# A paired BitLinear feed-forward kernel: left blocks made two pairs ahead, and one cast moved to the next pair

## The diff under test

All steps of a pair's left operand move one pair earlier: hp, sums, high and low halves of pair i + 2 are made in pair i (in pair i, they were those of i + 1), and SP turns both parts of pair i + 1 as the first thing in pair i. Inside a pair, DVE's `scale_h` moves from the front to behind the first chunk of act_h, and ACT's two `pair_high` to before and behind the last two gelus. The squares and rms of a tile are likewise made earlier, and in pairs the scale_tok load falls into even i. DVE's cast of ScalarE's rounded q (L898) moves from the end of a pair to the begin of the next, and SP turns that q there, ahead of the loads; the q of the pair's other group is turned behind them.

Cut to the loops over pairs (the loop before them makes pairs 0 and 1 in the same way):

```diff
 # SP
-                if n == 2 and t + 2 < NT:
+                if n == (0 if paired(g) else 2) and t + 2 < NT:
                     load_scale(t + 2)
...
             for i in range(NP):
                 g = W0 + 2 * i
                 if i + 1 < NP:
                     turn_pair(i + 1, 0)
-                else:
-                    turn_h(W1)
+                    turn_pair(i + 1, 1)
+                if i >= 1:
+                    turn_quantised(g - 1)
+                loads(g)
                 turn_quantised(g)
-                loads(g)
-                if i + 1 < NP:
-                    turn_pair(i + 1, 1)
-                else:
-                    turn_h(W1 + 1)
                 loads(g + 1)
-                turn_quantised(g + 1)
+            turn_h(W1)
+            turn_quantised(W1 - 1)
+            turn_h(W1 + 1)
 # POOL
                 if i >= 1:
                     pair_second(i - 1)
-                if i + 1 < NP:
-                    pair_sums(i + 1)
-                    pair_low(i + 1, 0)
-                    pair_low(i + 1, 1)
-                else:
+                sum_downed(g)
+                if i + 2 < NP:
+                    pair_sums(i + 2)
+                    pair_low(i + 2, 0)
+                    pair_low(i + 2, 1)
+                elif i + 1 == NP:
                     low_part(W1)
                     low_part(W1 + 1)
-                sum_downed(g)
-                next_rms(g + 1)
+                if g % NG == 2 and g // NG + 2 < NT:
+                    rms_of(g // NG + 2)
                 sum_downed(g + 1)
 # ACT
                 pair_gelu(i, 0)
-                if i + 1 < NP:
-                    pair_high(i + 1, 0)
-                else:
-                    high_part(W1)
                 pair_copy(i, 1)
-                if i + 1 < NP:
-                    pair_high(i + 1, 1)
-                else:
-                    high_part(W1 + 1)
                 pair_gelu(i, 1)
                 pair_copy(i, 2)
...
+                squares(g // NG + 2, g % NG)
+                if i + 2 < NP:
+                    pair_high(i + 2, 0)
+                elif i + 1 == NP:
+                    high_part(W1)
                 pair_gelu(i, 2)
                 pair_gelu(i, 3)
+                if i + 2 < NP:
+                    pair_high(i + 2, 1)
+                elif i + 1 == NP:
+                    high_part(W1 + 1)
                 scale_downed(g + 1)
 # DVE
-                scale_h(g + 2)
-                scale_h(g + 3)
                 if i >= 1:
                     pair_first(i - 1)
+                    for n in range(quantised(g - 2), quantised(g - 1)):
+                        quantise(n, there=True)
                 quantise_step(g)
                 pair_first_chunk(i, 0)
+                if i + 2 < NP:
+                    scale_h(g + 4)
+                    scale_h(g + 5)
+                elif i + 1 == NP:
+                    scale_h(W1)
+                    scale_h(W1 + 1)
                 pair_add(i, 1)
...
                 pair_first_chunk(i, 1)
-                for n in late:
-                    quantise(n, there=True)
             pair_first(NP - 1)
+            for n in range(quantised(W1 - 2), quantised(W1 - 1)):
+                quantise(n, there=True)
```

More of the change, by code:

```diff
@@ L348, in _ @@
                     turn_h(g + AHEAD)
-                else:
-                    turn_pair(0, g + AHEAD - W0)
+                elif g + 1 == W0:
+                    turn_pair(0, 0)
+                    turn_pair(0, 1)
                 turn_quantised(g)
@@ L483, in _ @@
                     low_part(g + AHEAD)
-                elif g + AHEAD == W0:
-                    pair_sums(0)
-                    pair_low(0, 0)
-                else:
-                    pair_low(0, 1)
+                else:
+                    pair_sums(g + AHEAD - W0)
+                    pair_low(g + AHEAD - W0, 0)
+                    pair_low(g + AHEAD - W0, 1)
                 sum_downed(g)
@@ L494, in _ @@
                     weight_sum_low(g - 7)
+            rms_of(W0 // NG + 1)
             for i in range(NP):
@@ L513, in _ @@
                 sum_downed(g)
-                next_rms(g)
         @block.scalar
@@ L665, in _ @@
                 else:
-                    pair_high(0, g + AHEAD - W0)
+                    pair_high(g + AHEAD - W0, 0)
                 scale_downed(g)
@@ L682, in _ @@
                     squares(g // NG + 1, 2 * (g % NG))
+                elif g + 2 >= W0:
+                    squares(W0 // NG + 1, 2 * (g + 2 - W0))
+                    pair_high(g + 2 - W0, 1)
                 gelu(NJ * g)
@@ L717, in _ @@
                 scale_downed(g)
-                if g % NG == 1 or (g % NG == 0 and g > W1):
-                    squares(g // NG + 1, 2 * (g % NG))
                 if g < G:
@@ L994, in _ @@
                     scale_h(g + AHEAD)
-                elif g + AHEAD == W0:
-                    scale_h(W0)
-                    scale_h(W0 + 1)
+                else:
+                    scale_h(2 * (g + AHEAD) - W0)
+                    scale_h(2 * (g + AHEAD) - W0 + 1)
                 combine(NJ * g - 1)
@@ L1008, in _ @@
                 g = W0 + 2 * i
-                scale_h(g + 2)
-                scale_h(g + 3)
                 if i >= 1:
                     pair_first(i - 1)
+                    for n in range(quantised(g - 2), quantised(g - 1)):
+                        quantise(n, there=True)
                 quantise_step(g)
                 pair_first_chunk(i, 0)
+                if i + 2 < NP:
[4 more added lines that the diff above has]
+                    scale_h(W1 + 1)
                 pair_add(i, 1)
-                late = range(quantised(g), quantised(g + 1))
-                for n in late:
+                for n in range(quantised(g), quantised(g + 1)):
                     token_scale(n)
```

## What the kernel has to compute

```python
scale = cond @ norm_w.T + 1.0
ms = jnp.mean(x * x, axis=-1, keepdims=True)
h = x * (scale[:, None, :] * jax.lax.rsqrt(ms + EPS))
u = h @ up_w.T                                   # 256 -> 2 * 1024
val, gate = jnp.split(u, 2, axis=-1)
h = val * gelu(gate)
hq = act_quant(h)                                # per token, 127 / max|h|, rounded
wq = weight_quant(down_w)                        # ternary
y = hq @ wq.T                                    # 1024 -> 256
return y + x
```

## The kernel as it stood

| | us |
|---|---|
| median of three runs | 424.87 |
| the profiled execution | 423.69 |
| its span, first to last instruction | 421.9 |
| PE busy | 394.4 |
| DVE busy | 340.1 |
| ACT busy | 245.2 |
| POOL busy | 221.4 |

### One profiled run, no edit

How to read it: one execution, slowest core, us unless ns; L and a number is a source line. 1 busy time by engine, 2 the same in 40 slices (tenths; PEclk the granted TensorE clock), 3 DMA queues, 4 the chain that set the end, 5 groups by cost and what they waited for, 6 DMA issues and landing times.

```text
span 421.9 us, 6611 instructions
## 1 busy us (share of the span) xinstructions
PE 394.4 (93%) x2006; PEld 201.8 (48%) x2006; DVE 340.1 (81%) x651; ACT 245.2 (58%) x487; POOL 221.4 (52%) x288
## 2 busy tenths in 40 slices
PE   7999999999996997979979899897998989999996
PEld 4444445555553553534535455354543545455555
DVE  3698998869897795985958979797795988999874
ACT  3565565377675674646746667665764666633322
POOL 2042457567684664744747656675664764323112
PEclk9999999999999998999989999999998999999999
DMA  8165435865929486292691946939385383655433
GB/s 264 65 191 88 110 66 125 193 145 101 212 54 218 66 171 118 50 208 55 137 175 28 213 82 150 155 64 198 77 175 113 63 161 76 127 99 130 82 91 125
DMA packets 132027, 52.96 MB, mean 126 GB/s; under 512 B 123608, under 2 KB 127512, under 8 KB 131992
## 3 DMA queue, kind: packets, MB, share of 16 engines
q1 hardware_dynamic: 131704, 52.28, 59.3%
q10 hardware_dynamic: 288, 0.26, 0.2%
HBM read 13.60 MB, written 8.52 MB: 52 GB/s over the span
## 4 chain that ended last, share of the span: by engine, by line
PE 54%; DMA 14%; DVE 11%; issue 8%; SPq 5%; ACT 4%; POOL 1%; DVEq 0%; ACTq 0%; POOLq 0%
DMA hpT<-hp_hl 14%; PE ps_val L1087 6%; PE ps_val L1084 6%; PE ps_val L1089 6%; PE ps_gate L1089 5%; PE ps_gate L1084 5%; PE ps_gate L1087 5%; PE ps_y L1221 5%; PE ps_gate L1097 3%; PE ps_gate L1099 3%; PE ps_gate L1098 3%; ACT q_int L601 2%; DVE q_bf L906 2%; SPq L307 2%; DVE tmax L878 2%
## 5 line engine op out<-in xcount | busy, mean ns | idle before, releaser
L595 ACT ACTIVATE gel<-ps_gate,comp 128x512 f32<-128x512 f32 x88 | 59.5, 687 | 42.1 <-PE ps_gate L1099 20.2
L878 DVE TENSOR_REDUCE tmax<-act_h 128x1 f32<-128x1024 f32 x63 | 76.0, 1207 | 0.1
L455 POOL TENSOR_TENSOR y_out<-y_sc,x_sb 128x256 f32<-128x256 f32 x63 | 48.2, 768 | 52.6 <-ACT y_sc L626 45.7
L418 POOL TENSOR_TENSOR hp_hl<-hp,hp_hl 128x512 f16<-128x512 f32 x44 | 55.4, 1269 | 24.4 <-ACT hp_hl L568 24.4
L1221 PE MATMUL ps_y<-dw_q,qT 128*128 128x256 bf16 x504 | 64.7, 273 | 0.0
L1221 PEld LDWEIGHTS ps_y<-dw_q,qT 128*128 128x128 bf16 x504 | 49.2, 98 | 18.0 <-ACT y_sc L626 0.4
L848 DVE SCALAR_TENSOR_TENSOR act_h<-ps_val,comp,gel 128x512 f32<-128x512 f32 x44 | 32.9, 747 | 29.3 <-PE ps_val L1089 28.8
L1097 PE MATMUL ps_gate<-wt_hi,hpT 128*128 128x512 f16 x66 | 25.3, 383 | 20.9 <-DMA hpT<-hp_hl 20.9
L400 POOL TENSOR_TENSOR h_hl<-h,h_hl 128x256 f16<-128x256 f32 x18 | 12.8, 711 | 52.8 <-ACT h_hl L533 48.8
L558 ACT ACTIVATE gel<-ps_gate,comp 128x512 f32<-128x512 f32 x36 | 24.6, 683 | 26.5 <-PE ps_gate L1089 26.3
L901 DVE TENSOR_SCALAR q_int<-act_h,trec 128x1024 int16<-128x1024 f32 x42 | 37.7, 897 | 0.1
(11 more groups left out here) (145 smaller groups left out, 877.1 us busy)
## 6 DMA issues: line engine op xcount, KB each, us to landing
x_sb<-x SPq DMA_DIRECT2D x15, 512.0 KB, 5.8
out<-y_out SPq DMA_DIRECT2D x15, 512.0 KB, 3.9
w_in<-up_wT SPq DMA_DIRECT2D x4, 512.0 KB, 6.7
scale_tok<-scale_dram SPq DMA_DIRECT2D x15, 128.0 KB
dw<-down_wT SPq DMA_DIRECT2D x1, 1024.0 KB, 5.9
qT<-q_bf SPq DMA_TRANSPOSE x63, 3.1
hpT<-hp_hl SPq DMA_TRANSPOSE x44, 3.3
out<-y_out SPq DMA_DIRECT2D x4, 128.0 KB, 2.1
```

What stands on the lines that cost most here:

```text
L418: nc.gpsimd.tensor_tensor(hp_hl[:, i % 2, part, 1, :, :], hp[:, i % 2, part, :, :], hp_hl[:, i % 2, part, 0, :, :], ALU.subtract).then_inc ...
L455: nc.gpsimd.tensor_tensor(y_out[:, t % 2, n, :], y_sc[:, g % YS, :], x_sb[:, t % XS, n, :], ALU.add)\
L595: nc.scalar.activation(gel[:, place, :], bank[:, :], ACT.Gelu, scale=comp[:, n % 2, GATE:GATE + 1])\
L878: nc.vector.tensor_reduce(tmax[:, i:i + 1], act_h[:, g % HA, :, :], AX.XY, ALU.max, apply_absolute_value=True).then_inc(tmax_ready, 1)
```

## Measured

Run time went down by 5.1%.

The changed kernel takes 403.06 us (median of four runs, 402.71 to 403.29) against 424.82 (422.95 to 426.2) for the kernel before: a ratio of 0.949, with a 95% interval of 0.9453 to 0.9527. The forecast was 396.7, in a range of 394 to 405. The profiled execution took 402.95, where the sum had 395.5: 7.4 us were not foreseen, and they are the main matter of what follows.

What follows compares the result with a forecast made beforehand. PE was taken as the bound, losing 29.2 us to nine hpT waits (20.9 as recorded) and the half clock. 423.69 - 29.2 + 1.0 = 395.5 us profiled; with 1.2 to the median, 396.7, range 394 to 405.

Steps and rivals of the forecast that it cites:

- the wait moving to qT: Rival: q of group g - 3 lands 0.6 us late for PE in 10 pairs; 403 us, chance 0.11.
- DVE as the bound: Rival: casts and q_int all at their longest make a pair 11.78 us; about 403 us in all, chance 0.10.
- The waits and the clock: PE in the pairs: all nine hpT waits go, and the half clock's part with them; -29.2 us.
- That needs their data ready: Left operand in the pairs: turning hpT early on SP needs its data made two pairs ahead.
- ACT and the late cast's ring, 11.4 at worst: Ring through DVE, POOL, ACT and back, cast to cast: 11.4 us just fits into a pair's 11.46; cost nothing.
- DVE's period, 0.5 under PE: DVE in a pair: 10.75 us of work, 10.9 with rms_s, 0.5 under PE; cost nothing.
- The q turns: SP's two q turns in a pair: one wanted at 9.94, the other hidden by 0.7 us; cost nothing.
- The way out, 1.0: After the last pair, PE waits for group 56's turned h: 0 to 5.7 us, taken as 1.0.
- in the same wait: Way out: whatever group 57's turn is late lies within the wait before group 56.
- The way in: Pair 1's parts made beside group 11: holds up at most POOL's 2.23 + 2.72 us, once; taken as nothing.
- The slower rival, DVE blocked outright by POOL: Three DVE instructions in a pair each wait for a whole POOL low part, 1.36 us; 444 us, chance 0.03.
- threefold: Claim that these DVE instructions vary threefold in the trace, but in no row by a whole POOL low part.

Runs made afterwards that it cites:

- Experiment 2: The kernel before, with only SP's order changed: both hpT turns ahead of store and load, nothing made earlier; 394.08 us.
- experiment 3: The changed kernel with tile 5 of x loaded at group 9, and store and loads put back ahead of the hpT turns; 396.27 us.
- experiment 4: The changed kernel with tile 5 of x loaded at group 9, and the late cast back at its pair's end; 395.22 us.
- mended change: The changed kernel with one load moved: tile 5 of x is loaded beside group 9, not in pair 0; 396.34 us.
- experiment 5: An extra, unread DVE maximum over act_h (1.2 us) in each pair, added to the changed kernel with tile 5 of x loaded early; 396.57 us.
- order alone: The kernel before with both hpT turns ahead of store and load in SP's queue, and nothing made earlier; 394.08 us.
- experiment 1: The changed kernel with tile 5 of x loaded beside group 9 and not in pair 0; 396.34 us.
- experiments 5 to 8: Extra DVE maximum in the mended change (396.57 us), whole or half in the order alone (403.66, 394.67); way-out steps put back early in the mended change (394.79).

## Looking back

### Why the prediction was right in its mechanism and 6.4 us off

That 403.06 lies in the range is luck. The forecast's own range was 394 to 401; it was stretched to 405 for two rivals, the wait moving to qT and DVE as the bound, and neither came, but for one wait for qT of 0.93: the 6.4 us have another cause.

*The waits and the clock.* Right. All nine hpT waits went, and the half clock with them, but for pair 1; a pair is 11.46.

*"That needs their data ready", two pairs ahead.* Wrong as a need. Experiment 2 gets the same pairs without it, and experiment 3 gets them with the lead and without the order. The prediction costed the two as one step, and so didn't see that either is enough.

*ACT and the late cast's ring, 11.4 at worst.* Right that it costs nothing, but the sum of its steps was too tight: experiment 4 brings the cast's old wait back, and the pairs stay at 11.46.

*DVE's period, 0.5 under PE.* The sign was right, the size not: the mended change has room for 1.2 us more a pair (experiment 5), since the second group's cast and the quantising instruction got shorter, which the prediction did not follow. The rival in which DVE becomes the bound never came near in this kernel. In the order alone DVE, with its wait for ACT's q, sets the pace somewhere between 0.68 and 1.21 us of extra work.

*The q turns.* Nearly right: one wait for qT in all the pairs, 0.9. The timeline of PE after has it here:

```profile
207.00 1.03 PE L1222 MATMUL ps_y<-dw_q,qT 128*128 128x256 bf16 x8 [0.93 <-DMA qT<-q_bf]
```

*The way out, 1.0.* The size was right, the place wrong. Group 56 begins without a wait; group 57 waits 0.81. The prediction had put 57's lateness "in the same wait". SP's rows at the end of the pairs in the kernel after:

```profile
339.91 1.19 SPq L290 DMA_TRANSPOSE hT<-h_hl  x1
...
345.68 1.23 SPq L307 DMA_TRANSPOSE qT<-q_bf  x1
347.00 2.54 SPq L290 DMA_TRANSPOSE hT<-h_hl  x2
```

Group 57's turn stands behind a q turn that SP can't issue until 345.68, since its cast is now at the begin of what follows the pairs.

*The way in.* This is the step that failed: "pair 1's parts are now made beside group 11. What that holds up is at most POOL's 2.23 + 2.72, once; ... so I take nothing." It looked at the left operand's parts alone and took the squares along as "likewise made earlier", without asking whether the x that they read was there. Of the 7.4 us missing in the profiled execution, pair 1's 6.33 are this wait and the clock after it; experiment 1 takes it away for 6.7 in the medians. The rest is small waits in this trace: 0.93 for the q turn and 0.43 for a scaled y, in place of nothing. With the load moved, 396.34 stands against the 396.7 forecast, which flatters the sum a little: 1.2 of the 396.7 is the distance from the profiled execution to the median in the kernel before, and in the changed kernel that distance is 0.1. The profiled execution of experiment 1 took 396.15, 0.65 over the sum's 395.5.

*The slower rival, DVE blocked outright by POOL.* The Trainium skill, "SBUF — State Buffer", section "Who interferes with whom", has its rule. The traces agree: the cast that began ahead of POOL's low part took 0.43 us, and the 18 that began within one lasted until it was done (experiments 5 to 8). The wait is for what is left of POOL's instruction, though, where the prediction priced a whole one for each of three; and its "threefold" holds for the casts, not for the quantising instruction (752 to 1435). The traces do not show the time of the kernel going with it here, as the change takes the work of POOL out of the second group's cast and not into it.

### What to carry to other kernels

Where a transfer lands late, look first at what stands ahead of it in its queue: one moved line was worth as much here as making everything a stage earlier. Where a step is made earlier, ask of its first time in the loop, and of its last, whether each of its inputs is there by then, the loads above all; a steady-state sum is blind to that. And what a change leaves unused (here DVE's room) shows only when extra work is put there.

### What was not expected of the hardware

- The same cast of 128 x 1024 elements took 427 ns in the mean of 19 in one place and 1154 in another, and a quantising instruction of the same size 786 and 1509. The rows show what goes with it: whether POOL has an instruction under way when the cast begins.
- The kernel before spread over 21 us between executions (415 to 436), the changed kernels over 3 at most. The granted clock goes with it: 0.995 in the mean of the run of 415.41 us and 0.961 in that of 435.92, which by these means is some 15 of the 21 us (an estimate). The waits behind which the clock falls hang on when a DMA lands (3.0 to 7.0 us). I take the spread to come from that; no run tested it.
- A single wait of 4.5 us cost 6.3 in the one trace of it, as the granted clock fell behind it (matmuls of 0.63 in place of 0.38 us); a run with a mean clock of 1.000 was no shorter, which stays unexplained.
